# A vision tower in one launch: the normed input of the second attention made one slot later on ScalarE, and constant products at five more waits of the opening

## What was changed

In the plan of the third window (`F2`) the step `f_offset` moves from slot 2 to slot 3. ScalarE's `x_normed` of the second attention's chunk 0, four normed tiles and one small copy, then stands in slot 3, behind the two accumulator copies, the gelu, the high part and the first piece of the attention weights of that slot. In the opening, TensorE gets 22 more constant products in bank 3 at five places: 5 ahead of the first turn of the normed input, 6 behind it, 4 ahead of the maps of the latents, 4 ahead of the first turn of the probabilities and 3 ahead of the second.

```diff
-    F2 = plan(copy=3, post=4, added=4, f_stats=1, f_offset=2, f_main=4, f_rest=5, feat=(7, 8, 9), sums=(8, 9, 10),
+    F2 = plan(copy=3, post=4, added=4, f_stats=1, f_offset=3, f_main=4, f_rest=5, feat=(7, 8, 9), sums=(8, 9, 10),
               heads=11, temp=11, less=12, exp=13, pi=14, spread0=15)
...
             pe.wait_ge(const_in, N_CONST)
+            keep_busy(5, 3, True)
             turn_pe(pe, n_early(0), xn1, T_BANK)
+            keep_busy(6, 3, True)
             tok(2, 0)
             rest_turned(n_early(0), xn1, T_BANK)
             tok(2, 1)
             pe.wait_ge(attw_lo, 1)
             latents_pe(pe, 0)
             pe.wait_ge(maps, 9)
+            keep_busy(4, 3, True)
             for j in range(NJ):
                 u_pe(pe, 0, j)
             values_pe(pe, 0, 0)
...
             values_pe(pe, 0, 3)
             pe.wait_ge(probs_zero, 1)
             pe.wait_ge(sum_cols, 2 + NP)
+            keep_busy(4, 3, True)
             probs_pe(pe, 0, 0)
             turn_pe(pe, n_early(1), xn1, T_BANK)
+            keep_busy(3, 3, True)
             probs_pe(pe, 0, 1)
             context_pe(pe, 0, 0)
```

## What the kernel has to compute

```
h = patches(x) @ W_proj + b_proj, class token in front, + pos       # 32 x 37 tokens x 192
h = h + attention0(layernorm(h))     # 12 heads, scores from a rank-64 latent, softmax over 37 tokens
h = h + moe0(layernorm(h))           # 8 experts, top 2, gelu, then an output layer norm
h = h + attention1(layernorm(h))     # token statistics: features w = x @ w_qkv, softmax over tokens
h = h + moe1(layernorm(h))           # 8 experts, top 2, silu, and a shared expert
```

```
def _layernorm(x, axis=-1, eps=1e-05):
    m = jnp.mean(x, axis=axis, keepdims=True)
    v = jnp.var(x, axis=axis, keepdims=True)
    return (x - m) / jnp.sqrt(v + eps)
```

## The kernel as it stood

| what | value |
|---|---|
| time, median of 3 (lowest to highest) | 535.66 us (535.61 to 536.77) |
| the profiled execution: its time, its span | 534.93 us, 533.1 us |
| TensorE matmul busy | 470.1 us (88%) |
| VectorE, ScalarE, GpSimd busy | 333.0, 275.6, 274.2 us |
| chain that ended last, by engine | PE 50%, DVE 18%, ACT 11%, issue 7%, POOL 4% |
| one normed tile on ScalarE (L287), four to a chunk | 534 ns |
| one constant product (L2045): weight load, median | 192 ns |

### Profiler output for the unedited kernel

How to read it: one execution, slowest core, us unless ns; L and a number is a source line. 1 busy time by engine, 2 the same in 40 slices (tenths; PEclk the granted TensorE clock), 3 DMA queues, 4 the chain that set the end, 5 groups by cost and what they waited for, 6 DMA issues and landing times.

```text
span 533.1 us, 10823 instructions
## 1 busy us (share of the span) xinstructions
PE 470.1 (88%) x3914; PEld 447.0 (84%) x3914; DVE 333.0 (62%) x1006; ACT 275.6 (52%) x626; POOL 274.2 (51%) x342
## 2 busy tenths in 40 slices
PE   3878998989899987797998899689999999999993
PEld 2867977978898986797888789588999999899992
DVE  4445357546566755677856687688956697565541
ACT  4344446564666365665558556475456534534330
POOL 0735533254436332763866599784765166334331
PEclk9989799699899988899999999999999999999998
DMA  8900010400020014000205054010300030003000
GB/s 314 391 1 1 1 41 2 146 2 1 17 79 1 1 37 160 1 2 8 87 2 164 15 166 144 0 38 24 101 19 1 2 106 17 1 2 104 18 2 17
DMA packets 21926, 29.77 MB, mean 56 GB/s; under 512 B 7296, under 2 KB 17352, under 8 KB 21360
## 3 DMA queue, kind: packets, MB, share of 16 engines
q1 hardware_dynamic: 21872, 29.07, 16.6%
HBM read 28.07 MB, written 0.99 MB: 55 GB/s over the span
## 4 chain that ended last, share of the span: by engine, by line
PE 50%; DVE 18%; ACT 11%; issue 7%; POOL 4%; DVEq 0%; POOLq 0%; ACTq 0%
PE banks L222 20%; ACT xn L287 4%; PE banks L664 4%; DVE z_raw L1724 2%; PE banks L640 2%; PE banks L1937 2%; PE banks L1933 2%; PE banks L1938 2%; PE banks L1935 2%; PE banks L1934 2%; PE banks L1837 2%; DVE score_max_recip L550 2%; ACT zh L1311 1%; PE banks L650 1%; DVE h L1636 1%
## 5 line engine op out<-in xcount | busy, mean ns | idle before, releaser
L1115 POOL TENSOR_TENSOR z<-z_raw,zh 128x296 fp32r<-128x296 f32 x136 | 111.9, 824 | 177.9 <-ACT zh L1311 177.9
L1311 ACT ACTIVATE zh<-z_raw 128x296 fp32r<-128x296 f32 x136 | 60.6, 445 | 68.9 <-DVE z_raw L1724 68.6
L1711 DVE TENSOR_TENSOR z_raw<-gates,banks 128x296 f32<-128x296 f32 (+1 forms) x88 | 40.3, 458 | 43.0 <-PE banks L222 34.5
L1306 ACT ACTIVATE banks<-banks 128x296 f32<-128x296 f32 x72 | 29.0, 403 | 50.5 <-PE banks L222 50.4
L222 PE MATMUL banks<-xh,gate_up_high 128*128 128x296 f32 x144 | 46.5, 323 | 3.1 <-DVE z_raw L1724 1.7
L1303 ACT ACTIVATE banks<-banks,pack 128x296 f32<-128x296 f32 x64 | 30.6, 478 | 24.3 <-PE banks L222 24.2
L222 PE MATMUL banks<-xl,gate_up_high 128*128 128x296 f32 x144 | 43.1, 299 | 0.0
L222 PE MATMUL banks<-xr,gate_up_low 128*128 128x296 f32 x144 | 43.1, 299 | 0.0
L222 PE MATMUL banks<-xr,gate_up_high 128*128 128x296 f32 x144 | 43.0, 299 | 0.0
L222 PE MATMUL banks<-xh,gate_up_low 128*128 128x296 f32 x144 | 42.9, 298 | 0.0
L222 PE MATMUL banks<-xh,big 128*128 128x296 f32 x128 | 35.1, 358 | 5.6 <-DVE z_raw L1724 5.1
(11 more groups left out here) (272 smaller groups left out, 1551.7 us busy)
## 6 DMA issues: line engine op xcount, KB each, us to landing
gates<-gate_rows_of_chunks SPq DMA_DIRECT2D x68, 148.0 KB, 4.0
gate_up_low_raw<-in_w_ffn SPq DMA_DIRECT2D x9, 512.0 KB, 4.6
big_raw<-in_w_ffn SPq DMA_DIRECT2D x3, 1024.0 KB, 14.5
big_raw<-in_patches SPq DMA_DIRECT2D x3, 888.0 KB, 10.7
down_low_raw<-in_w_ffn SPq DMA_DIRECT2D x9, 128.0 KB, 4.6
mid_raw<-in_w_att SPq DMA_DIRECT2D x1, 1152.0 KB, 7.3
mid_raw<-in_patches SPq DMA_DIRECT2D x2, 444.0 KB, 4.1
out<-h SPq DMA_DIRECT2D x4, 222.0 KB
```

The lines of the kernel that those rows point to most:

```text
L1115: pool.tensor_tensor(zl[:, s % RING1], zg[:, s % RING1], zh[:, s % RING1].bitcast(F32), ALU.subtract).then_inc(low_done, 1)
L1306: act.activation(gate_bank(s), gate_bank(s), ACT.Silu).then_inc(activated, 1)
L1311: act.activation(zh[:, s % RING1], zg[:, s % RING1], ACT.Copy).then_inc(high_done, 1)
L1711: dve.tensor_tensor(z[q:q + n], gates[e][q:q + n], banks[q:q + n, UP, 0:NT], ALU.mult).then_inc(times_up_done, 2 * n // 128)
```

## On the chip

The edit saved 1.6% of the run time.

The changed kernel took 525.37 us (median of 4, 524.67 to 527.29), against 535.63 us for the kernel before (median of 4). The two medians lie 10.3 us apart. The ratio on record, which is not their quotient, is 0.9843 with a 95% interval of 0.9802 to 0.9884: 8.4 us less, between 6.2 and 10.6. The profiled execution, the longest of the four, took 527.29 us with a span of 525.5 us; the mean granted clock of TensorE rose from 0.960 to 0.981.

The account below looks back on a forecast made before the run. The prediction saw two bounds: TensorE's 3.65 us wait for ScalarE's copies in the third window and the opening's lower clock. It summed 4 and 3.5 us to 7.5, from 535.66 to 528.2 us, between 525.0 and 532.0.

Parts of the forecast that it names:

- the first term: Third window: with the copies ahead of the normed tiles, the 3.65 us TensorE wait goes; 4 us counted after later losses.
- the second: Opening: constant products in the waits keep TensorE at the full clock; 3.5 us taken of a possible 5.1.
- The copies ahead of the tiles: Third window: copies start when the accumulator is done; about 1.3 us of lower clock also goes, later waits return some; 4 us.
- what later waits return: Third window: the tiles' 1.86 us should hold the turn of the normed input by about half a microsecond.
- The opening's clock: Opening: two stretches behind waits, at granted clocks 0.86 and 0.62, return to the full clock; 3.5 us.
- The bound from the granted clock: Opening: at the full clock, up to 1.7 us less over 12 us at 0.86 and 3.4 over 9 us at 0.62.
- the discount: Opening: 3.5 us taken of the 5.1, since TensorE's own order is the chain in the longer stretch.
- The price of the products: Opening: 22 products at 0.19 us each; groups of 0.95, 1.15, 0.77, 0.58 us fit waits of 1.4, 1.5, 0.9, 0.7 us.
- The way to the other side: Behind the opening: lower clock on about 20 us more of busy TensorE costs 10 us, giving 538 us; slower given 0.03.

## Afterwards

### Why the prediction was right

The main cause is that the change removes two kinds of lost time. The constant products keep TensorE at its full clock for the work behind the opening's waits, worth 1.5 us by 41 us and 3.0 us more by 64 us. And the accumulator copies no longer stand behind four normed tiles, which cuts a wait of TensorE in the third window from 3.65 to 0.23 us; the move wins 3.5 us by itself, and 2.4 to 2.6 us in the changed kernel, where a transfer comes too late for its new order. The two make about 7 us of the 8.4 us (6.2 to 10.6) by which the kernel is faster. About 7 us lies inside the interval too. What there may be beyond it shows in the traces as stretches at the lower clock elsewhere, which came in one execution and not in another. In the traces, products and move, each run alone, gave their own steps and nothing at the place of the other.

The forecast of 528.2 us added 4 us for the move and 3.5 us for the products. Both mechanisms were right. That their sum, 7.5 us, is so near the 7 us of the two traces is partly luck: the first term was about 1.5 us too large and the second 1 us too small.

- **The copies ahead of the tiles, forecast at 4 us: the mechanism was right, the size too large.** The move alone took 529.76 us at a ratio of 0.9889 (0.9807 to 0.9970); in its trace it won 3.5 us in the third window. Filling the same wait with constant products and leaving the order alone did not shorten it: behind it only the 1.3 us of lower clock came back by the mixture's addition. So the gain is a wait taken out of the chain. The forecast also took off what later waits return: it put the turn of the normed input half a microsecond late. With the move alone that wait was 0.48 us, in the changed kernel 1.52 us.
- **What the forecast did not see there: the transfer of the attention weights.** In the slot, a weight copy stands ahead of the normed tiles. ScalarE reached it 8.4 us earlier than with the move alone, and the transfer had come only 7.3 us earlier, so a wait of 0.27 us became one of 1.30 us, and the tiles were late by as much. This is the difference between the 3.5 us of the move alone and the 2.4 us of the changed kernel. What is won ahead of the third window is thus in part lost at its transfer.
- **The opening's clock, forecast at 3.5 us out of a possible 5.1: too small, 4.5 us.** The bound from the granted clock (0.86 over 12 us is 1.7, 0.62 over 9 us is 3.4) was a good measure, and 88% of it arrived, so the discount was larger than needed. In the second stretch TensorE's order is the chain (in the trace before it runs through TensorE from 53.68 us on). The trace's chain does not reach back into the first stretch; there only the 1.5 us won speak for it. All four traces with the first 15 products have the full clock at 24 to 42 us; all four without them have a lower stretch between 29 and 40 us. All four with the last 7 have the full clock at 52 to 61 us, and the four without 0.62 or, once, 0.81. The times agree: with the first 15 alone the kernel was 1.3 us faster (0.6 slower to 3.2 faster), with the last 7 alone 3.3 us (1.3 to 5.2).
- **The price of the products, forecast at 0.19 us each: wrong in size, without consequence.** That is one weight load for each product, but the trace counts 44 records for the 22 products, two weight loads and two matmul records for each, and the five groups stand for 5.8 us together (1.29, 1.53, 1.04, 1.06 and 0.86), not 4.2. The forecast set four groups against waits and left out the one ahead of the maps of the latents, where the kernel before waits 1.10 us. They still fit: TensorE still waits 0.16 and 0.23 us behind the first two groups and 0.21 us behind the last.
- **The way to the other side, 10 us lost to the clock later on: it did not come, but the mechanism is real in both directions.** In one trace of the changed kernel the clock stayed up at 92 to 104 us and 3.0 us were won; 4.3 us were lost behind 232 us, nearly all in two places where it then fell. In a second trace of the same kernel neither large step came. These parts differ between two executions of one kernel, so they are not credited to the change. Between the two traces they nearly cancel: the first trace shows 7.7 us less and the second 11.0, and 2.9 us of that difference were there ahead of 25 us already, where no edit acts; its cause was not looked for.

The times by themselves are too rough for such a split. The 22 products alone gave 6.7 us (2.1 to 11.2) and the move alone 5.9 us (1.6 to 10.3), together more than the whole change. The sizes above are from traces, one for each kernel and two for the changed one.

The Trainium skill, in "TensorE: Matmul & The Clock Gate", Part 1, states that "the default state is throttled, and activity releases the throttle". The traces agree as far as they go: products of constants, which change no data, took the stretch from 0.62 to 1.00. The same part of the Trainium skill states that the monitor of the clock runs on by itself and is not reset when a kernel starts, so that the point at which the clock changes varies from run to run. It says so of the start; the traces here show such a difference further on, with 1.00 and 0.65 at 92 to 104 us in two executions of one kernel.

### What to carry to other kernels

Where a stretch of busy TensorE shows a granted clock below 1 behind a row of short waits, one minus the clock, times its length, is a first estimate of what products of constants in those waits can win, if TensorE's order is the chain there (here 1.5 us of 1.7 and 3.0 us of 3.4); take the time of such a product from the trace and keep the group shorter than the wait. Where an in-order engine does work that is needed later ahead of work that another engine stands still for, exchange the two, and look at what stands between their new places, a transfer above all: here a late one took back about 1 us of 3.5. Before a step in a single trace is credited to an edit, look whether a kernel without that edit has it too.

### What the runs showed of the hardware

- The lower clock (0.5 granted, 1.2 GHz) fell at different places in executions of code that was the same up to there. At 92 to 104 us the kernels without a product in the opening had 0.60, 0.62 and 1.00, those with all 22 had 1.00, 0.65 and 1.00. Such a fall cost about 3 us where TensorE is the chain, as much as a whole part of this change. It may be one reason why the kernel before took anywhere from 531.91 to 538.25 us, which no run here shows.
- A fall of the clock cost about the same at either of two places of the opening. With 14 constant products added only in the third window, behind 200 us, it came at 36 to 40 us in place of 29 to 33 us, and by 41 us that kernel was 0.2 us ahead of the kernel before, while the kernels without either fall were 1.5 us ahead.
- A product of 128 x 112 constants in plain fp32 shows as two matmul records, with about 0.11 us from the start of one to the start of the next at the full clock (12 records in 1.53 us, the length of the last one included).
